# Cross attention's end: feed-forward product, two norms, turning and Gram matrix tile by tile in one stage

**Trace summary.** The page is one execution under the profiler, slowest core; times in us unless marked ns, Lnnn a source line. Parts: engine busy times, 40 slices in busy tenths (PEclk is TensorE's granted clock), DMA queues, the critical chain, the costliest instruction groups (busy, mean ns, idle before and its releaser), DMA issues. The chain is left out here.

```text
span 2485.2 us, 34016 instructions
## 1 busy us (share of the span) xinstructions
PE 2177.0 (88%) x12318; PEld 1487.9 (60%) x12318; DVE 1639.0 (66%) x4179; ACT 986.8 (40%) x2077; POOL 889.1 (36%) x513
## 2 busy tenths in 40 slices
PE   8788888998996897699896888869888899999997
PEld 3355555633663897366474444336655788888886
DVE  6699999713656112546327997541479788888886
ACT  2498988512855331315424776032100312112210
POOL 0298888102532984214102655431401210111110
PEclk9899999999998899799998898979899999999998
DMA  3121111000005575300101000030030000000001
GB/s 102 44 81 47 51 48 51 2 11 0 1 1 193 207 239 174 101 1 2 58 0 41 1 1 1 1 117 0 1 136 1 3 1 1 1 1 1 1 1 34
DMA packets 63803, 109.34 MB, mean 44 GB/s; under 512 B 12498, under 2 KB 44115, under 8 KB 61973
## 3 DMA queue, kind: packets, MB, share of 16 engines
q1 hardware_dynamic: 62100, 102.98, 12.6%
q0 software_dynamic: 1536, 4.20, 0.5%
HBM read 94.19 MB, written 12.98 MB: 43 GB/s over the span
## 5 line engine op out<-in xcount | busy, mean ns | idle before, releaser
L749 POOL TENSOR_TENSOR XT<-mamba_DU,scan_BS 128x1024 f32<-128x1024 f32 x128 | 299.0, 2364 | 148.4 <-DMA scan_BS<-mamba_rows 110.8
L878 DVE TENSOR_TENSOR_SCAN scan_H<-scan_AB,XT 128x512 f32<-128x512 f32 x256 | 296.3, 1209 | 8.1 <-POOL XT L749 4.8
L3022 PE MATMUL ex_HP<-XT,pe_DOWN 128*128 128x256 f32 x1024 | 249.9, 391 | 6.3 <-PEq L2758 5.5
L3053 PE MATMUL ex_OP<-pe_UP,ex_GH 128*128 128x256 f32 x1024 | 231.5, 380 | 0.0
L3083 ACT ACTIVATE ex_GH<-ex_HP 128x512 f32<-128x512 f32 x128 | 76.4, 598 | 380.8 <-PE ex_HP L3022 346.1
L763 PEld LDWEIGHTS scan_TP<-ident,scan_H 128*128 128x128 f32 x1024 | 120.1, 142 | 157.2 <-DVE scan_H L878 81.2
L808 ACT ACTIVATE scan_AB<-mamba_E,mamba_AA 128x510 f32<-128x510 f32 x256 | 198.7, 776 | 37.9 <-DVE scan_H L878 33.5
L3022 PEld LDWEIGHTS ex_HP<-XT,pe_DOWN 128*128 128x128 f32 x1024 | 194.5, 195 | 31.9 <-issue 5.7
L3053 PEld LDWEIGHTS ex_OP<-pe_UP,ex_GH 128*128 128x128 f32 x1024 | 194.3, 190 | 25.9
L772 PE MATMUL scan_YT<-mamba_BC,ident 128*128 128x512 f32 x384 | 198.5, 599 | 4.1 <-ACT scan_YS L824 2.3
L763 PE MATMUL scan_TP<-ident,scan_H 128*128 128x128 f32 x1024 | 147.7, 278 | 45.8 <-DVE scan_H L878 45.8
(11 more groups left out here) (449 smaller groups left out, 4535.3 us busy)
## 6 DMA issues: line engine op xcount, KB each, us to landing
moe_W<-in_L_ffn_w SPq DMA_DIRECT2D x32, 1024.0 KB, 7.6
scan_BS<-mamba_rows SPq DMA_DIRECT2D x64, 256.0 KB, 3.2
pe_DOWN<-in_L_ffn_down SPq DMA_DIRECT2D x1, 4096.0 KB, 12.6
pe_UP<-in_L_ffn_up SPq DMA_DIRECT2D x1, 4096.0 KB, 22.7
moe_dispatch<-moe_BOTH SPq DMA_DIRECT2D x1, 2560.0 KB, 14.2
experts_XE<-moe_dispatch SPq DMA_DIRECT2D x16, 160.0 KB, 2.4
moe_answers<-experts_YE SPq DMA_DIRECT2D x16, 160.0 KB, 3.4
XT<-in_xT SPq DMA_DIRECT2D x4, 512.0 KB, 5.6
```

The costliest lines, as they stand in the source:

```text
L749: pool.tensor_tensor(BU[:, r % 2, cs], tokens(DU, cs, r // DS), row, ALU.mult).then_inc(bu_ready, 1)
L878: v.tensor_tensor_scan(H[:, r % 2, c], AB[:, n % 2, :], BU[:, r % 2, c], 0.0, ALU.mult, ALU.add).then_inc(h_ready, 1)
L3022: ins = pe.matmul(HP[:, n % 2, a, :], DOWN[:, k, 2 * q + a, :], XT[:, k, b * BLK:(b + 1) * BLK], start=(k == 0), stop=(k == KD - 1))
L3053: ins = pe.matmul(OP[:, m % 2, 0:D], GH[:, b % 2, j, a * P:(a + 1) * P], UP[:, j, :], start=(j == 0), stop=(j == J2 - 1))
```

**Starting point.**

| what | us |
|---|---|
| time, median of 3 | 2488.77 |
| the profiled execution's own time | 2487.0 |
| its span | 2485.2 |
| PE busy in the span | 2177.0 (88%) |
| DVE busy in the span | 1639.0 (66%) |
| PE busy in 1711.0 to 1767.0, the second product | 55.49 of 56.00 |
| PE busy in 1767.0 to 1777.9, end of the first norm and start of the second | 0.00 of 10.90 |
| PE busy in 1777.9 to 1787.0, granted clock 0.50 | 8.39 of 9.10 |
| PE busy in 1787.0 to 1801.0, granted clock 1.00 | 14.00 of 14.00 |

**Reference program.**

```python
# _L1_xattn_ref, end: x is [2048 tokens, 256]
h = layernorm(xt, g_ffn, b_ffn)
h = jax.nn.gelu(h @ W1 + b1, approximate=False) @ W2 + b2
xt = xt + h
return layernorm(xt, g_norm_out, b_norm_out)
# around it
x = _layernorm(x + _L1_xattn_ref(x, ...), axis=-1)
# _L1_ffn_ref, start
q = jnp.einsum('bnd,de->bne', x, w_q)
mean = jnp.mean(q, axis=(0, 1))
var = jnp.var(q, axis=(0, 1))
```

**Change tried.** The two stages become one, `finish_gram`, which runs tile by tile. In turn t of the loop TensorE makes the product of tile t, turns tile t - 4 and adds tile t - 5 to the Gram matrix. VectorE adds the product to Z and takes its statistics, normalises X of tile t - 2, normalises Z of tile t, and adds Z of tile t - 1 to X with its statistics. GpSimd applies scale and bias to tile t and centres tile t - 4; the layer norm of every fourth tile, which was GpSimd's, is VectorE's now. The product has two PSUM buffers where it had four, and the turned tile two where it had four. Operations on four tiles at a time (X + Z) or two (centring) work on one.

```diff
@@ -2099,9 +2099,7 @@
                       loads=Loads(nc, "s4ln2", [(LN[:], io["L1_xattn_ffn_ln"])]), ahead=[mlp_loads])
             next_inputs = sides_inputs(nc, io)
             mlp(nc, "s4mlp", XT, W1, B1, HT, ACT.Gelu, mlp_loads, Z, B2, next_inputs.loads)
-            finish_norm(nc, "s4ln3", X, None, ident, mlp_product(HT, W2), total=lambda t: Z[:, t, :],
-                        base=lambda t: Z[:, t, :], out=lambda t: Z[:, t, :], affine=GB, needs=[mlp_loads])
-        norm_gram(nc, "s4norm", X, Z, XT, ident, FO, next_inputs.GS)
+            finish_gram(nc, "s4end", X, Z, XT, ident, FO, next_inputs.GS, mlp_product(HT, W2), GB, mlp_loads)
     return next_inputs
 
 
@@ -2573,23 +2571,30 @@
     return x.ready()
 
 
-def norm_gram(nc, name, X, base, XT, ident, XC, GS):
...
+def finish_gram(nc, name, X, Z, XT, ident, XC, GS, residual, affine, needs):
+    LATE = 4
     with Stage(nc, name) as st:
...
+        R = st.ps("R", [P, 2, 512])
+        TP = st.ps("TP", [P, 2, 512])
         GP = st.ps("GP", [P, KD, 512])
         RP = st.ps("RP", [P, 512])
         RC = st.ps("RC", [P, 512])
         ROW = st.sb("ROW", [P, D])
...
+        raw = st.sb("raw", [P, 2, 2, 6])
+        MV = st.sb("MV", [P, 2, NT, 2])
+        RS = st.sb("RS", [P, 2, NT])
+        residual_ready = st.sem("residual_ready")
+        residual_read = st.sem("residual_read")
         stats_ready = st.sem("stats_ready")
         std_ready = st.sem("std_ready")
...
+        normed = st.sem("normed")
+        affine_done = st.sem("affine_done")
+        stats2_ready = st.sem("stats2_ready")
+        std2_ready = st.sem("std2_ready")
+        normed2 = st.sem("normed2")
         turned = st.sem("turned")
         turned_read = st.sem("turned_read")
         row_ready = st.sem("row_ready")
@@ -2598,96 +2603,117 @@
         centered = st.sem("centered")
         gram_ready = st.sem("gram_ready")
         dve_chain = st.sem("dve_chain")
...
+        pool_chain = st.sem("pool_chain")
 
         with st.block() as block:
...
             @block.tensor
             def _(pe):
                 def turn(t):
...
+                    pe.wait_ge(normed2, t + 1)
+                    if t >= 2:
+                        pe.wait_ge(turned_read, t - 1)
                     for k in range(KD):
...
+                        ins = pe.transpose(TP[:, t % 2, k * P:(k + 1) * P], X[:, t, k * P:(k + 1) * P], ident[:, 0:P])
                     ins.then_inc(turned, 1)
...
                     if t == 0:
                         pe.matmul(RP[:, 0:D], ident[:, ONES:ONES + P], X[:, 0, :], start=True, stop=True)
                         for k in range(KD):
                             ins = pe.matmul(RC[:, k:k + 1], X[:, 0, k * P:(k + 1) * P], ident[:, ONES:ONES + 1], start=True, stop=True)
                         ins.then_inc(row_ready, 1)
...
+                def gram(t):
+                    if t == 0:
+                        pe.wait_ge(ones_ready, 1)
+                    pe.wait_ge(centered, t + 1)
+                    for m in range(KD):
+                        ins = pe.matmul(GP[:, m, 0:GW_], XC[:, t, m * P:(m + 1) * P], XC[:, t, 0:GW_], start=(t == 0), stop=(t == NT - 1))
+                    return ins
+                needs.wait(pe)
+                for t in range(NT + LATE + 1):
+                    if t < NT:
+                        if t >= 2:
+                            pe.wait_ge(residual_read, t - 1)
+                        residual(pe, t, R[:, t % 2, 0:D]).then_inc(residual_ready, 1)
+                    if 0 <= t - LATE < NT:
+                        turn(t - LATE)
+                    if t > LATE:
+                        ins = gram(t - LATE - 1)
                 ins.then_inc(gram_ready, 1)
+            @block.vector
+            def _(v):
+                ch = Chain(v, dve_chain)
+                def total(t):
+                    v.wait_ge(residual_ready, t + 1)
+                    v.tensor_tensor(Z[:, t, :], R[:, t % 2, 0:D], Z[:, t, :], ALU.add).then_inc(residual_read, 1)
+                    v.wait_ge(residual_read, t + 1)
+                    ch.link(v.bn_stats(raw[:, 0, t % 2, :], Z[:, t, :]))
+                    v.bn_aggr(MV[:, 0, t, :], raw[:, 0, t % 2, :]).then_inc(stats_ready, 1)
+                def norm(t):
+                    v.wait_ge(stats_ready, t + 1)
+                    v.wait_ge(std_ready, t + 1)
+                    ch.link(v.reciprocal(RS[:, 0, t:t + 1], RS[:, 0, t:t + 1]))
+                    v.tensor_scalar(Z[:, t, :], Z[:, t, :], MV[:, 0, t, 0:1], RS[:, 0, t:t + 1], ALU.subtract, ALU.mult).then_inc(normed, 1)
+                def join(t):
+                    v.wait_ge(affine_done, t + 1)
+                    ch.link(v.tensor_tensor(X[:, t, :], X[:, t, :], Z[:, t, :], ALU.add))
+                    ch.link(v.bn_stats(raw[:, 1, t % 2, :], X[:, t, :]))
+                    v.bn_aggr(MV[:, 1, t, :], raw[:, 1, t % 2, :]).then_inc(stats2_ready, 1)
+                def norm2(t):
+                    v.wait_ge(stats2_ready, t + 1)
+                    v.wait_ge(std2_ready, t + 1)
+                    ch.link(v.reciprocal(RS[:, 1, t:t + 1], RS[:, 1, t:t + 1]))
+                    v.tensor_scalar(X[:, t, :], X[:, t, :], MV[:, 1, t, 0:1], RS[:, 1, t:t + 1], ALU.subtract, ALU.mult).then_inc(normed2, 1)
+                for t in range(NT + 2):
+                    if t < NT:
+                        total(t)
+                    if 0 <= t - 2 < NT:
+                        norm2(t - 2)
+                    if t < NT:
+                        norm(t)
+                    if 0 <= t - 1 < NT:
+                        join(t - 1)
+            @block.gpsimd
+            def _(pool):
+                ch = Chain(pool, pool_chain)
+                needs.wait(pool)
+                pool.memset(XC[:, :, D:GW_], 1.0).then_inc(ones_ready, 1)
+                for t in range(NT + 4):
+                    if t < NT:
+                        pool.wait_ge(normed, t + 1)
+                        ch.link(pool.tensor_tensor(Z[:, t, :], Z[:, t, :], affine[:, 0, :], ALU.mult))
+                        pool.tensor_tensor(Z[:, t, :], Z[:, t, :], affine[:, 1, :], ALU.add).then_inc(affine_done, 1)
+                    u = t - 4
+                    if u >= 0:
+                        if u == 0:
+                            pool.wait_ge(row_copied, 1)
+                        pool.wait_ge(normed2, u + 1)
+                        pool.tensor_tensor(XC[:, u, 0:D], X[:, u, :], ROW[:], ALU.subtract).then_inc(centered, 1)
 
             @block.scalar
             def _(act):
...
+                for t in range(NT + 4):
+                    if t < NT:
+                        act.wait_ge(stats_ready, t + 1)
+                        act.activation(RS[:, 0, t:t + 1], MV[:, 0, t, 1:2], ACT.Sqrt, bias=ident[:, EPS5:EPS5 + 1]).then_inc(std_ready, 1)
+                    if 0 <= t - 1 < NT:
+                        act.wait_ge(stats2_ready, t)
+                        act.activation(RS[:, 1, t - 1:t], MV[:, 1, t - 1, 1:2], ACT.Sqrt, bias=ident[:, EPS5:EPS5 + 1]).then_inc(std2_ready, 1)
+                    u = t - 4
+                    if u >= 0:
+                        act.wait_ge(turned, u + 1)
+                        act.activation(XT[:, :, u * P:(u + 1) * P], TP[:, u % 2, 0:D].rearrange("p (k n) -> p k n", k=KD),
+                                       ACT.Copy).then_inc(turned_read, 1)
+                        if u == 0:
+                            act.wait_ge(row_ready, 1)
+                            act.activation(ROW[:], RP[:, 0:D], ACT.Copy, scale=1.0 / P).then_inc(row_copied, 1)
                 act.activation(GS[:, :, D + 1], RC[:, 0:KD], ACT.Copy, scale=1.0 / P)
                 act.wait_ge(gram_ready, 1)
                 for m in range(KD):
```

More of the change, by code:

```diff
@@ L2573, in sides_inputs @@
     return x.ready()
-def norm_gram(nc, name, X, base, XT, ident, XC, GS):
-    LAG = 3
+def finish_gram(nc, name, X, Z, XT, ident, XC, GS, residual, affine, needs):
+    LATE = 4
     with Stage(nc, name) as st:
-        TP = st.ps("TP", [P, 4, 512])
+        R = st.ps("R", [P, 2, 512])
+        TP = st.ps("TP", [P, 2, 512])
         GP = st.ps("GP", [P, KD, 512])
@@ L2584, in norm_gram @@
         ROW = st.sb("ROW", [P, D])
-        raw = st.sb("raw", [P, NT, 6])
-        MV = st.sb("MV", [P, NT, 2])
-        RS = st.sb("RS", [P, NT])
+        raw = st.sb("raw", [P, 2, 2, 6])
[3 more added lines that the diff above has]
+        residual_read = st.sem("residual_read")
         stats_ready = st.sem("stats_ready")
         std_ready = st.sem("std_ready")
-        scale_ready = st.sem("scale_ready")
-        normed_dve = st.sem("normed_dve")
-        normed_pool = st.sem("normed_pool")
+        normed = st.sem("normed")
[3 more added lines that the diff above has]
+        normed2 = st.sem("normed2")
         turned = st.sem("turned")
@@ L2600, in norm_gram @@
         dve_chain = st.sem("dve_chain")
-        def apply(eng, t):
```

(12 more changed lines are left out.)

**Effect.** New time over old: 0.9944, so faster.

| kernel | median us | ratio to before, 95% interval |
|---|---|---|
| before | 2488.77 (2488.15 to 2490.81, 5 runs) | |
| changed | 2475.12 (2473.74 to 2478.96, 5 runs) | 0.9944 [0.993, 0.9959] |
| changed, measured again | 2477.14, before 2487.8 beside it | 0.9953 [0.9936, 0.9969] |

The change makes the kernel about 0.5% faster: 13.7 us in the first comparison, 10.7 us in the second. The profiled execution took 2473.74 us, its span is 2471.7 us against 2485.2.

The account below looks back on a forecast made before the run. TensorE was taken to bound the merged stage: products 55.5 us, 11 us of interleaved work and 1 us reference row reach 1779, a 9 us tail 1788, not 1802. Less 1 us set aside: 2475.5 us, range 2471 to 2481.

Parts of the forecast that it names:

- 14 us from the changed stage: From the second products to the Gram matrix's copy: the stage was to end at 1788 in place of 1802 us.
- 1 us set aside: Taken off the forecast gain for small stretches of the pace.
- Main cause: Turning and Gram products, 17.4 us for 16 tiles, exposed behind the last second product, would be laid between the products.
- The pace: In the merged stage TensorE needs 3.47 + 1.09 = 4.56 us a tile; VectorE, about 3.4 us, and GpSimd stay hidden.
- What would have made it slower: VectorE and GpSimd contending: six large operations at 0.6 or 0.7 us, VectorE 5.2 us a tile, kernel 2491 us.
- The serial tail: At the stage's end, the last tile's total, statistics, norms, root, scale and bias, centring, Gram products and copy: 9 us.
- Everything behind is serial and moves up: Stages after the Gram matrix's copy simply start earlier, by the 14 us saved in the changed stage.

**Why the prediction held in its time and missed in two of its terms.**

The time was forecast as 2475.5 us and measured as 2475.12. The sum behind it was 14 us from the changed stage less 1 us set aside, which gives 2475.8; 2475.5 was written. Measured in the profiles were 8.5 us in that stage and 3.4 us in the stage behind it, and 1.8 us of the profiled pair lie ahead of the change, where a second profile of the changed kernel came 2.8 us later. So the total agrees by luck: a tail that was estimated 4.6 us too short was made up for by gains outside the changed stage that the forecast did not have. Beside the second set of runs the gain was 10.7 us, not 13.

- **Main cause: right.** The kernel got faster because work that only began when the last product was done now runs beside the products. The second norm, turning and Gram matrix were exposed behind the last product; beside the products they are hidden. Between last product and turning, TensorE stood 11.3 us before, and stands 3.3 us at the end of the new stage. The stretch from the first sum of product and Z to the Gram matrix's copy fell from 86.5 to 78.0 us. With the single stage kept but the second norm and all behind it put off until the products were done, that stretch took 83.1 us and the kernel 2486.03 us. So 5.1 of the 8.5 us hang on the overlap; 3.4 us are left when the two stages are merely joined and worked in single tiles. The next stage took 4.7 us more there than in the changed kernel, for which the cause is open (last point). What has to lie beside the products is the chain of norms: with the second norm and the turning left there but the Gram products of the first eleven tiles moved behind the last product, the stretch took 70.4 us, because TensorE then had work while the last tiles were normed.
- **The pace: right.** The forecast was 4.56 us a tile, set by TensorE. Tiles in the middle take 4.55 us; VectorE's ten groups sum to 52.0 us for 16 tiles, 3.25 us each (forecast about 3.4). The last sum comes 68.8 us behind the start of the products (1709.39 to 1778.21), where the forecast had 67.5 us and 1 us set aside.
- **What would have made it slower: absent but for the stage's end.** VectorE's large operations, feared at 0.6 to 0.7 us beside GpSimd, took 413 to 451 ns on average. Only in the tail, beside a row of four centrings, did two of them take 0.91 and 0.95 us, 1 us more together.
- **The serial tail: missed.** It was put at 9 us and took 13.55 us, from the last tile's sum to the end of the copy. The estimate followed VectorE's chain alone. GpSimd, in its order, did the scale and bias of tile 15 before it centred tile 11, so TensorE stood 3.33 us, its clock fell to half, and the products still to be made followed at up to 2.15 us a tile instead of 1.09. With four centrings moved ahead in GpSimd's order the tail took 10.3 us at full clock; with TensorE kept busy in the wait and the order unchanged, 10.9 us. So 3.2 us of the 4.6 us missed come from GpSimd's order: 2.6 are the clock, and 0.6 stay at full clock, which VectorE's longer operations beside the centrings can account for. The remaining 1.3 us are the tail as it is without both, 10.3 us where 9 were estimated; in it TensorE still waits 2.18 and 0.77 us for ScalarE's copies of turned tiles.
- **"Everything behind is serial and moves up": missed.** The forecast gave the next stage no change of its own. But that stage took 156.2 us in both profiles of the changed kernel and 159.6 us before, with the same code. Its granted clock was 0.98 against 0.96, and over eight profiles with that code the order of its times is the order of its clocks, which is a match over single profiles and not an experiment: 156.2 us at 0.98, 157.8 at 0.97, 159.6 at 0.96, 160.9 at 0.94, 162.4 at 0.92, 163.3 at 0.91, 165.3 at 0.90.

The Trainium skill's page "TensorE: Matmul & The Clock Gate" says in its Part 1 that the array's clock has two states, half and full rate, and that the same kernel pays for a different number of slow matmuls from run to run. The traces agree: slices of one microsecond show 0.50 or 1.00, but for those in which the clock moves, and in two profiles of the changed kernel the first feed-forward product, up to the start of the second, took 57.9 us at clock 0.97 and 58.6 us at 0.96. The untouched work ahead of the change ended anywhere from 1713.1 to 1717.3 us in eight profiles; how much of that spread is the clock is not shown.

Why the changed kernel meets fewer half-clock stretches behind its stage than the others is not settled. With the first eleven tiles' Gram products moved behind the last product the stage was 7.5 us shorter than the changed kernel's, 7.1 us of that were lost in the next one, and the kernel took 2477.13 us beside 2477.14.

**What to carry to other kernels.**

Where a chain of small engines follows a stage that TensorE fills, spread it tile by tile beside the products: the gain is TensorE's idle time and the half clock behind it, bounded by the work that TensorE still has to do. Then walk the last tiles through each engine's own order, since an engine that works in its own order and takes the newest tile first can hold up an older one that another engine waits for. And read a gain of a few microseconds at the stage and at the stages behind it: here 7.5 us won in one stage was not there in the kernel's time.

**What the runs showed of the hardware that was not expected.**

- A stand of the same length was followed by the half clock in some kernels and not in others. At the stage's end TensorE stands 2.40 us (the copy and one barrier). In the changed kernel the clock stays at 1.00 behind it; with the first eleven tiles' Gram products moved behind the last product it is 0.50 in the first microseconds of the next stage; with the last product made once more to fill TensorE's wait of 3.3 us, TensorE resumed at 1792.76 and the clock fell more than a microsecond later, at work. What decides it is not shown.
- Keeping the clock up in one place did not keep it up in the next. Four kernels without any half clock in that stretch had 157.8 us (four centrings moved ahead), 162.4 (the kernel before, with TensorE's idle time filled), 163.3 (the Gram products moved behind the last product) and 165.3 (the wait of 3.3 us filled) in the next stage. The changed kernel, with seven microseconds of half clock in the stretch, had 156.2.
- VectorE's normalising of a tile took 0.91 us instead of 0.41, and the adding of Z behind it 0.95 instead of 0.42, beside four centrings of GpSimd in a row (normalising from 1781.99 us, centrings from 1782.03). That is seen at the changed kernel's end, in both of its profiles, and not in the middle tiles. With the second norm late, where the centrings come one at a time, the adding took 0.42 us and the centring beside it 0.84 instead of 0.72.
